# New prologue for a two-layer graph attention kernel: V in 8 chunks between the first units, its first product on GpSimd, later loads 9 to 11

**Profiler page.** The page is one execution under the profiler, slowest core; times in us unless marked ns, Lnnn a source line. Parts: engine busy times, 40 slices in busy tenths (PEclk is TensorE's granted clock), DMA queues, the critical chain, the costliest instruction groups (busy, mean ns, idle before and its releaser), DMA issues.

```text
span 926.8 us, 33565 instructions
## 1 busy us (share of the span) xinstructions
PE 860.6 (93%) x14668; PEld 851.2 (92%) x14668; DVE 663.8 (72%) x1275; ACT 714.2 (77%) x1243; POOL 284.2 (31%) x551
## 2 busy tenths in 40 slices
PE   6229979999999999999999999999999999999786
PEld 5129979999999999999999999999999999999775
DVE  5963546767777777767777777777776777777788
ACT  4478979888979787888888797878888888978101
POOL 3543042314242322323132423233241314232012
PEclk9659999999999999999999999999999999999999
DMA  7999993889797979698997979796979989830043
GB/s 138 113 234 109 109 115 38 95 88 97 80 96 83 97 80 102 75 102 89 92 100 80 95 82 96 82 103 74 103 81 97 100 83 94 83 39 8 25 98 69
DMA packets 52162, 84.03 MB, mean 91 GB/s; under 512 B 10480, under 2 KB 18736, under 8 KB 51760
## 3 DMA queue, kind: packets, MB, share of 16 engines
q0 software_dynamic: 33792, 67.11, 74.1%
q1 hardware_dynamic: 17024, 13.73, 5.1%
q10 hardware_dynamic: 1200, 1.05, 0.4%
HBM read 278.99 MB, written 4.23 MB: 306 GB/s over the span
## 4 chain that ended last, share of the span: by engine, by line
PE 85%; DVE 7%; issue 4%; ACT 1%; POOL 1%; DMA 0%; DVEq 0%; POOLq 0%; ACTq 0%
PE psA L904 48%; PE psL L926 23%; PE psT L885 12%; DVE sums L670 1%; PE psL L871 1%; DVE adj_ring L557 1%; DVE sums L515 1%; ACT below L761 1%; DVE adj_ring L452 0%; PE psA L851 0%; DMA adj_ring<-x 0%; DVE adj_ring L689 0%; DVE adj_ring L555 0%; PE psT L834 0%; POOL adj_ring L208 0%
## 5 line engine op out<-in xcount | busy, mean ns | idle before, releaser
L761 ACT ACTIVATE below<-s_rows,t_column 128x512 int8<-128x512 f32 x1024 | 634.4, 717 | 6.8 <-DVE masks L502 6.8
L904 PE MATMUL psA<-V,masks 128*128 128x130 f16 x8192 | 509.0, 221 | 33.4 <-DVE masks L506 33.3
L904 PEld LDWEIGHTS psA<-V,masks 128*128 128x128 fp8e4 x8192 | 476.9, 98 | 35.1 <-issue 28.5
L515 DVE TENSOR_TENSOR sums<-sums,psL 128x258 f32<-128x258 f32 x480 | 202.8, 424 | 180.4 <-PE psL L926 173.5
L926 PE MATMUL psL<-h,adj_ring 128*128 128x129 f16 x3968 | 266.6, 221 | 7.7 <-DVE sums L515 7.4
L926 PEld LDWEIGHTS psL<-h,adj_ring 128*128 128x128 fp8e4 x3968 | 236.1, 98 | 9.7 <-DVE sums L515 9.6
L502 DVE TENSOR_TENSOR masks<-psT,below 128x1024 uint16<-128x1024 uint16 x256 | 177.1, 692 | 47.4 <-PE psT L885 22.4
L506 DVE TENSOR_TENSOR masks<-psT,masks 128x1024 uint16<-128x1024 uint16 x256 | 177.1, 692 | 8.7
L885 PE MATMUL psT<-ident,adj_ring 128*128 128x128 bf16 x2048 | 157.3, 220 | 0.0
L208 POOL DMA_DIRECT2D adj_ring<-adj x64 | 50.1, 784 | 314.9 <-PE psL L926 267.5
L885 PEld LDWEIGHTS psT<-ident,adj_ring 128*128 128x128 bf16 x2048 | 126.0, 98 | 0.2
(11 more groups left out here) (154 smaller groups left out, 382.0 us busy)
## 6 DMA issues: line engine op xcount, KB each, us to landing
adj_ring<-adj POOLq DMA_DIRECT2D x64, 1024.0 KB, 14.4
s_rows<-s_dram SPq DMA_DIRECT2D x2, 1536.0 KB, 21.6
xb<-x SPq DMA_DIRECT2D x16, 128.0 KB, 7.9
x_dram<-xb SPq DMA_DIRECT2D x16, 128.0 KB, 2.0
out<-adj_ring SPq DMA_DIRECT2D x8, 256.0 KB, 2.6
adj_ring<-x SPq DMA_DIRECT2D x2, 512.0 KB, 5.9
adj_ring<-x ACTq DMA_DIRECT2D x2, 512.0 KB, 6.4
s_rows<-s_dram SPq DMA_DIRECT2D x1, 768.0 KB, 12.5
```

Source lines behind the costliest of these rows:

```text
L515: dve.tensor_tensor(acc[:, ct:ct + GT, :], acc[:, ct:ct + GT, :], psL[:, i, 0:GW].rearrange("p (t w) -> p t w", w=HW), ALU.add).then_inc(a ...
L761: last = act.activation(G[:, u % GB, q, :, l], srow[:, rows], ACT.Sign, bias=tcol[:, tile:tile + 1])
L904: last = pe.matmul(psA[:, b, VW * k:VW * k + VW], mask[:, q, b * P:b * P + P, l], V[:, tile, VP * k:VP * k + VW], start=(c == 0 and q == 0 ...
```

**Old kernel.**

- median of 3 runs: 929.62 us (928.05 to 930.83)
- profiled execution: 928.94 us, span 926.8 us
- TensorE busy, span: 860.6 us (93%)
- VectorE busy: 663.8 us (72%)
- ScalarE busy: 714.2 us (77%), of it `below` (L761) 634.4 us in 1024 instructions of 717 ns
- VectorE masks (L502, L506): 692 ns each, 128x1024 of 16 bits
- GpSimd busy: 284.2 us (31%)
- chain that ended last: PE 85%, DVE 7%, issue 4%, ACT 1%

**Computes.**

```python
x = x + gat(max(layernorm(x), 0), adj, W, a)        # x: 8192 x 64, adj: 8192 x 8192 int32, 0 or 1
x = x + agg(max(layernorm(x), 0), adj, U)

def gat(h, adj, W, a):
    Wh = h @ W
    e = leaky_relu((Wh @ a[:64])[:, None] + (Wh @ a[64:])[None, :], 0.2)
    attention = softmax(where(adj > 0, e, -9e15), axis=1)
    return elu(attention @ Wh)

def agg(x, adj, U):
    return relu((adj.T @ x) @ U.T / adj.sum(axis=0)[:, None])
```

**Change tried.** V is made in 8 chunks of 8 tiles. GpSimd makes the product with e1 (before VectorE's) and the low part of the e2 half (before ScalarE's) as well. Of the chunks only the first is done before the first masks; VectorE's and ScalarE's parts of the others stand between the first eight units. The scratch of V moves behind the other scratch. The first 512 values of s are spread over the partitions by four matmuls of ones with diagonal matrices, without DRAM. The last of the four `below` instructions of every unit is VectorE's, in all 256 units. Loads 4 and 5 are issued during V, 6 and 7 behind it, 8 after the mean of Wh, and 9 to 11 between GpSimd's later steps. The alpha and beta factors, the squares and the norm are moved in their engines' order.

```diff
-S_PARTS = ((0, 512), (512, 2048), (2048, 5120), (5120, 8192))
+S_PARTS = ((512, 2048), (2048, 5120), (5120, 8192))
...
-UT = 16
+UT = 8
+NV = NB // UT
...
-        vt = [over(4 * N, P, 2, UT, DX), over(6 * N, P, 2, UT, DX)]
...
+        vt = [over(at + 3472 + 4160 * i, P, 2, UT, DX) for i in range(2)]
+        diag = M[:].rearrange("p a b n -> p (a b n)").bitcast(F32)[:, 0:ROWS].rearrange("p (b n) -> p b n", b=B)
...
+            pool.wait_ge(sem("i_s"), 1)
+            for b in range(B):
+                pool.tensor_scalar(diag[:, b], identf[:], s0[:, b:b + 1], 1.0, ALU.mult,
+                                   ALU.mult).then_inc(sem("i_diag"), 1)
+
             def v_product(c):
                 tiles = slice(UT * c, UT * c + UT)
                 if c >= 2:
@@ -241,28 +249,48 @@
                 pool.tensor_tensor(vt[c % 2][:, 1, :, 0:D], Wh[:, tiles, 0:D],
                                    columns(ev2, tiles.start, tiles.stop, D), ALU.mult).then_inc(sem("v_t2"), 1)
 
-            def v_rest(c):
+            def v_product1(c):
+                tiles = slice(UT * c, UT * c + UT)
+                if c >= 2:
+                    pool.wait_ge(sem("v_lo1"), c - 1)
+                pool.tensor_tensor(vt[c % 2][:, 0, :, 0:D], Wh[:, tiles, 0:D],
+                                   columns(ev1, tiles.start, tiles.stop, D), ALU.mult).then_inc(sem("v_p1"), 1)
+
+            def v_low(c):
                 tiles = slice(UT * c, UT * c + UT)
                 pool.wait_ge(sem("v_t2"), c + 1)
                 pool.wait_ge(sem("v_te2"), c + 1)
                 pool.wait_ge(sem("v_hi2"), c + 1)
                 pool.tensor_tensor(vt[c % 2][:, 1], vt[c % 2][:, 1], V[:, tiles, VP:VP + DX],
                                    ALU.subtract).then_inc(sem("v_rest2"), 1)
-
-            pool.wait_ge(sem("i_ev"), 1)
-            for c in (0, 2):
-                v_product(c)
-                v_product(c + 1)
-                v_rest(c)
-                v_rest(c + 1)
-            pool.wait_ge(sem("v_lo1"), 4)
-            pool.wait_ge(sem("v_lo2"), 4)
-            for n in range(B, 2 * B):
+                pool.wait_ge(sem("v_rest2"), c + 1)
+                pool.tensor_scalar(V[:, tiles, VP + DX:VP + VW], vt[c % 2][:, 1], LOW, 1.0, ALU.mult,
+                                   ALU.mult).then_inc(sem("v_lo2"), 1)
+
+            pool.wait_ge(sem("i_ev"), 2)
+            v_product(0)
+            v_product1(0)
+            for c in range(NV):
+                if c + 1 < NV:
+                    v_product(c + 1)
+                v_low(c)
+                if c + 1 < NV:
+                    v_product1(c + 1)
+                if c == 2:
+                    pool.wait_ge(sem("i_ps_Wh"), 16)
+                    pool.wait_ge(sem("i_sq"), 4)
+                    load(B)
+                if c == 5:
+                    load(B + 1)
+            for n in range(B + 2, 2 * B):
                 load(n)
+            pool.wait_ge(sem("i_sumsq"), 4)
             pool.memset(acc[:], 0.0).then_inc(sem("i_sums"), 1)
             pool.wait_ge(sem("i_mean_Wh"), 1)
-            for n in range(2 * B, SLOTS):
-                load(n)
+            pool.wait_ge(sem("v_lo1"), NV)
+            pool.wait_ge(sem("v_lo2"), NV)
+            pool.wait_ge(sem("s_stored"), 16)
+            load(2 * B)
...
+                if u in (US + 3, US + 5, US + 8):
+                    load(2 * B + 1 + (u - US - 3) // 2)
...
+            def row_factors():
+
+                need("i_tmax")
+                need("i_s")
+                dve.tensor_scalar(z, s0, t_max, 1.0 - SLOPE, ALU.add, ALU.mult).then_inc(sem("i_z"), 1)
+                need("i_z")
+                dve.tensor_scalar(alpha[:], z, 0.0, None, ALU.min).then_inc(sem("i_z_alpha"), 1)
+                dve.tensor_scalar(beta[:], z, -1.0, 0.0, ALU.mult, ALU.min).then_inc(sem("i_z_beta"), 1)
+
+            def below(u):
+
+                for k, (lo, hi) in enumerate(S_PARTS):
+                    if u == lo // ROWS * US:
+                        need(f"s_landed{k}", 16)
+                if u == 0:
+                    need("i_neg_t")
+                    need("s_first")
+                after(dve, m2_ready, u - GB + 1)
+                rows = slice(u // US * ROWS, (u // US + 1) * ROWS)
+                tile = 2 * PAIRS * (u % US) + 2 * PAIRS - 1
+                dve.tensor_scalar(G[:, u % GB, PAIRS - 1, :, 1], srow[:, rows], ntcol[:, tile:tile + 1], -1.0,
+                                  ALU.is_lt, ALU.mult).then_inc(g_last, 1)
 
             def masks(u):
 
                 dve.wait_ge(t_ready, u + 1)
                 dve.wait_ge(g_ready, u + 1)
+                dve.wait_ge(g_last, u + 1)
                 after(dve, l1_done, B * (u - 1))
                 dve.tensor_tensor(M[:, u % 2, 1, :], pTw[u % 2],
                                   G[:, u % GB].rearrange("p q i l -> p (q i l)").bitcast(U16),
@@ -554,31 +600,35 @@
                     need("v_lo2", c - 1)
                 dve.tensor_scalar(buf[:, 1, :, D], e2[:, tiles], VMAX, None, ALU.mult).then_inc(sem("v_te2"), 1)
                 dve.tensor_scalar(buf[:, 0, :, D], e1[:, tiles], VMAX * LOW, None, ALU.mult).then_inc(sem("v_t1"), 1)
-                dve.tensor_tensor(buf[:, 0, :, 0:D], Wh[:, tiles, 0:D], columns(ev1, tiles.start, tiles.stop, D),
-                                  ALU.mult).then_inc(sem("v_t1"), 1)
 
             def v_low(c):
 
                 tiles = slice(UT * c, UT * c + UT)
                 need("v_hi1", c + 1)
-                need("v_t1", 2 * c + 2)
+                need("v_p1", c + 1)
+                need("v_t1", c + 1)
                 dve.scalar_tensor_tensor(out=V[:, tiles, DX:VW], in0=V[:, tiles, 0:DX], scalar=-LOW,
                                          in1=vt[c % 2][:, 0], op0=ALU.mult, op1=ALU.add).then_inc(sem("v_lo1"), 1)
 
             v_part(0)
+            below(0)
+            below(1)
             v_part(1)
             v_low(0)
-            v_low(1)
-            v_part(2)
-            v_low(2)
-            v_part(3)
-            v_low(3)
             masks(0)
             for u in range(NU):
                 if u == LAG + 1:
                     need("i_sums")
                 if u > LAG:
                     add(u - LAG - 1)
+                if u + 2 < NU:
+                    below(u + 2)
+                if u + 2 < NV:
+                    v_part(u + 2)
+                if u + 1 < NV:
+                    v_low(u + 1)
+                if u == 1:
+                    row_factors()
...
-                if 3 <= g < 7:
-                    q, bl = g - 3, slice(16 * (g - 3), 16 * (g - 3) + 16)
+                if 1 <= g < 5:
+                    q, bl = g - 1, slice(16 * (g - 1), 16 * (g - 1) + 16)
...
                 need("v_t2", c + 1)
                 need("v_te2", c + 1)
                 act.activation(V[:, tiles, VP:VP + DX], buf[:, 1], ACT.Copy).then_inc(sem("v_hi2"), 1)
-                need("v_t1", 2 * c + 2)
+                need("v_t1", c + 1)
+                need("v_p1", c + 1)
                 act.activation(V[:, tiles, 0:DX], buf[:, 0], ACT.Copy, scale=1 / LOW).then_inc(sem("v_hi1"), 1)
 
-            def v_low(c):
-
-                tiles, buf = slice(UT * c, UT * c + UT), vt[c % 2]
-                need("v_rest2", c + 1)
-                act.activation(V[:, tiles, VP + DX:VP + VW], buf[:, 1], ACT.Copy, scale=LOW).then_inc(sem("v_lo2"), 1)
-
-            v_high(0)
-            v_high(1)
-            v_low(0)
-            v_low(1)
-            v_high(2)
-            need("i_z_alpha")
-            act.activation(alpha[:], alpha[:], ACT.Exp).then_inc(sem("i_alpha"), 1)
-            need("i_z_beta")
-            act.activation(beta[:], beta[:], ACT.Exp).then_inc(sem("i_beta"), 1)
+            need("i_ps_s")
+            act.activation(srow[:, 0:ROWS], psA[:, 2, :], ACT.Copy).then_inc(sem("s_first"), 1)
+            need("s_first")
 
             def below(u):
 
                 rows = slice(u // US * ROWS, (u // US + 1) * ROWS)
                 after(act, m2_ready, u - GB + 1)
                 for q in range(PAIRS):
-                    for l in range(2):
+                    for l in range(2 - q // (PAIRS - 1)):
                         tile = 2 * PAIRS * (u % US) + 2 * q + l
                         last = act.activation(G[:, u % GB, q, :, l], srow[:, rows], ACT.Sign,
                                               bias=tcol[:, tile:tile + 1])
@@ -784,9 +823,6 @@
                     need("p_sq", s + 1)
                     act.activation(p1[:], p1[:], ACT.Relu, scale=HSCALE).then_inc(sem("a_relu"), 1)
 
-            v_low(2)
-            v_high(3)
-            v_low(3)
             for u in range(NU):
                 for k, (lo, hi) in enumerate(S_PARTS):
                     if u == lo // ROWS * US:
@@ -796,6 +832,13 @@
                 if u >= US + 2:
                     post((u - 2) // US - 1, (u - 2) % US)
                 below(u)
+                if u < NV:
+                    v_high(u)
+                if u == 2:
```

(59 more changed lines are left out.)

**Effect.** New time over old: 0.9831, so faster.

The changed kernel takes 913.44 us (median of 4 runs, 912.21 to 916.44) against 929.69 us of the kernel before (median of 4). The ratio is 0.9831, 95% interval 0.9801 to 0.9862: 16.25 us faster (12.8 to 18.5 by the interval).

What follows compares the result with a forecast made beforehand. TensorE, busy 100 of 100 us, was taken to bound the steady stretch, so time returns only before and in the first units: 11.7 + 3, about 15 us, giving 915 us, range 908 to 923, with 0.92 for faster.

Steps and rivals of the forecast that it cites:

- The first matmuls, forecast at 41 to 43 us: Start of the first attend matmuls: with only V's chunk 0 before the masks, 21 us earlier than the 62.6 before.
- Units 1 to 7 at 4.8 us, unit 8 near 80 us: Each unit waits for its V chunk, GpSimd's 4.4 us plus some delay; unit 8 starts near 80 us instead of 91.7.
- Units 8 to 27 at 51 to 54 us, 55.8 before: With three ScalarE signs a unit and later loads, this stretch was to take 2 to 4 us less.
- Steady units: After unit 28 nothing gained, as TensorE is full; VectorE's extra 0.6 us operation per unit raises it from 73.6 to about 92.
- the strongest way to a slower kernel: VectorE's extra operation, held up beside GpSimd's, limits 228 later units; 0.1 us more each costs 23 us, giving 938 us.
- The sum, 15 us: Total gain over the whole kernel: 11.7 + 3, about 15 us.
- Its two terms, 11.7 at unit 8 and 3 up to unit 28: 11.7 us from unit 8 starting near 80 instead of 91.7; 3 us from units 8 to 27 running faster.

**Why the prediction was right.**

**The main cause.** The kernel is 16.25 us faster because TensorE starts on the first unit at 40.4 us instead of 62.6 and then works beside the making of V. Of these 22.2 us 8.8 are lost again in units 0 to 7, which take 37.7 us instead of 28.9 with V made beside them; 2.3 come back in units 8 to 27, which makes the 15.7 us at unit 28. Two parts of the change are needed together. With the first 512 values of s sent through DRAM again, the first signs waited until 43.95 us for the DMA and the kernel took 925.87 us, 12.4 us more. With all eight chunks of V made before the first unit it took 932.14 us, 3.1 us more than the kernel before (929.05 beside it). So V between the units without the early s keeps 3.7 us of the gain, and the early s without it none, with V divided as it is now.

**The first matmuls, forecast at 41 to 43 us:** they started at 40.4, and at 38.8 to 40.2 in the traces of four other kernels that keep the early s and V between the units. The forecast took it for granted that s is at hand in time; this rests on the four matmuls of ones that spread it, which the prediction named in no term of its sum. It is the step with the largest price, 12.4 us.

**Units 1 to 7 at 4.8 us, unit 8 near 80 us:** one chunk took GpSimd 4.45 us (forecast 4.4), the units 4.71 us on average, and unit 8 started at 78.1. The forecast gave GpSimd as the only pacemaker, and that was too simple. The chain of waits lies on GpSimd from 52.4 to 64.6 us only, where units 3, 4 and 5 start 4.46 and 4.45 us apart. Units 0, 1 and 6 were long because TensorE's own matmuls were slow: 3.62, 3.26 and 3.60 us for 32 of them at a low granted clock (0.54 from 40 to 50 us, 0.66 from 69 to 74 us), 1.98 in the other units. So that the average met 4.8 is in part luck. VectorE is close behind GpSimd too: with the product of Wh and e1 moved to VectorE GpSimd had 6.5 us less work between 30 and 70 us, and the time from the start of unit 0 to that of unit 8 was 37.6 us instead of 37.7. VectorE's operations stretch beside GpSimd's: in that kernel its low part of V took 0.7 us alone and up to 3.0 us.

**Units 8 to 27 at 51 to 54 us, 55.8 before:** they took 53.5, but this term came out right by luck, from two errors that cancelled. A wait was missing: VectorE's sign instruction stood 6.28 us beside GpSimd's 7.0 us memset of the sums, and TensorE stood idle for 3.47 us and then ran unit 9's matmuls in 3.30 us instead of 1.98. With that memset given out in eight pieces, one a unit, the stretch took 48.5 us and the kernel 906.68. (Cut into 16 pieces that ran back to back it gave nothing: 913.17.) The memset was there before too, but VectorE then had only masks to do beside it, and those kept their 0.69 us. Against this, the gain without the memset's wait was larger than the forecast 2 to 4 us: 7.3 (55.8 less 48.5). Of it 3.2 us between units 10 and 27 are VectorE's share of the signs (46.7 us with all four on ScalarE, 43.5 with three). The other 4 us go with what else changed in that stretch; before, GpSimd stood in the issue of load 11 until 115.8 us and TensorE then waited 1.99 and 2.93 us for masks, now it waits 0.76 once. That the later loads are the cause of this was argued from the traces and not tried alone. ScalarE's signs, taken as 0.71 us each, start 0.61 us apart in a row (four in 2.46 us), so four of them pace a unit at 2.45 us; the 2.8 us measured before have the waits of 1.99 and 2.93 us in them.

**Steady units:** forecast as unchanged, and they are: the lead is 15.7 us at unit 28 and 15.7 us at the last strip's scaling. VectorE's new operation is 0.48 to 0.55 us rather than 0.6, and its busy time rose to 83.9 of 100 us instead of the forecast 92: the new operation starts about 0.09 us before the one ahead of it ends, and the mask behind it starts 0.08 us before its own end, so that it adds 0.31 us to the busy time of a unit and not 0.48. So the strongest way to a slower kernel, VectorE as the limit in 228 units, stayed away: from 160 to 840 us the operation took 0.521 us on average, 0.04 more than alone, and TensorE is busy 100 of 100 us with it as without it. For the kernel as a whole VectorE's share of the signs is neither gain nor loss that these runs can tell: with all signs on ScalarE it took 912.72 us.

**The sum, 15 us:** 16.25 measured, 15.7 in the traces at unit 28. Its two terms, 11.7 at unit 8 and 3 up to unit 28, were 13.4 and 2.3; the mechanism of the first held in the main, the second hid the missing wait.

**What to carry to other kernels.**

Before a prologue is cut up, list every input that the first unit waits for. Here V in pieces between the units was worth 3.7 us without an early s and 16.25 with it, and an early s with all of V ahead of the first unit was worth nothing. Where an operation moves to VectorE, look for long GpSimd instructions beside it, above all a memset that was harmless while VectorE did other kinds of work, and give it out in pieces with a wait between them.

**What the runs showed of the hardware.**

A VectorE instruction can be held for longer than one GpSimd instruction. The fp32 sign instruction (0.48 us alone) took 6.28 us beside one memset of 7.0 us, 8.05 us beside 16 memsets of 7.6 us in all that ran back to back, and 0.66 us beside one of 0.96 us with a wait behind it. The Trainium skill, page "SBUF — State Buffer", section "SBUF: two separate sides", states that VectorE and GpSimd share a pair of ports under an exclusive lock: when a GpSimd operation meets a VectorE operation in a 2-port mode (or one with two inputs in SBUF, if GpSimd's reads SBUF), the one that starts first gets the pair for its whole instruction and the other fully blocks. The 6.28 us agree with that; the 8.05 us go beyond it, as VectorE did not get in between two of the 16 pieces.

This is shown for memsets and not for every chain of GpSimd instructions. While V was made, GpSimd's operations of about 1 us also followed each other without a pause (1.04 us from 54.63, 1.22 us from 55.64), and yet VectorE's sign got in there after 0.2 us:

```profile
55.31 0.66 DVE L539 TENSOR_SCALAR below<-s_rows,neg_t_column 128x512 int8<-128x512 f32 x1
```

What makes the difference is not shown.

Not every VectorE operation waits. The masks, 16-bit with one operand in PSUM, took 0.69 us beside the memset, while the sign and a 64x128 fp32 operation (4.96 us beside it) waited.

The idle time had a second price. TensorE stood idle for 3.47 us ahead of unit 9 in the changed kernel, the granted clock was 0.83 on average from 80 to 90 us, and unit 9's 32 matmuls took 3.30 us where 1.98 is usual at the clock of 1.00, which is the 2.4 GHz level. Behind an idle time of 1.71 us unit 6's took 3.60 us.
